# Message weights from PSUM, and fewer identity products, in a graph-attention block

## The chip, the cores and the metric

One core of a Trainium2 chip runs the whole program. The metric is the device time of one execution in microseconds (us), as the median over several runs.

## The reference, cut to what matters

The program is one block of a graph network: a layer norm, a graph attention layer plus a linear attention layer added to the input, then a mixture of two expert layers. What the change touches is the graph attention over 206250 edges sorted by their target node:

```python
h = (x @ W.T).reshape(n, H, D)                      # H = 8 heads of D = 32
alpha = leaky(a_src.h[src] + a_dst.h[dst] + sum(relu(edge_attr @ edge_W.T + b) * h[dst]))
amax = segment_max(alpha, dst)
ex = exp(alpha - amax[dst])
out = segment_sum(h[src] * ex[..., None], dst) / segment_sum(ex, dst)[dst]
```

For each edge there are 8 weights `ex`, one for each head, and each multiplies 32 values of the gathered source row. That product is the message.

## The kernel before

The kernel is written engine by engine: each engine has its own instruction list, and the lists meet at semaphores (`wait_ge` and `then_inc`).

The edges are cut into 110 groups of 1875, a group into 15 tiles of 125 edges (an edge for each partition). A tile's source rows are gathered by an indirect DMA that GpSimd (POOL) issues: `gathers`, L777, 15 of them for a group, in five pieces of three tiles. `Gr` holds the rows of two groups, and a piece of it may be overwritten once TensorE has added up that piece of two groups earlier (`f_agg`).

The other engines run a software pipeline in `step`, with eight slots `u` (two tiles in each, one in the last). In a step two groups are worked on:

- For group `gx` the edge scores: TensorE makes an edge encoding (L978) and the node values (L982), ScalarE applies relu (`encode`, L1205), VectorE multiplies (`product`, L1562) and adds up over each head (`add_up`, L1568).
- For group `gy = gx - 1` the softmax and the messages: VectorE adds the gathered part of the score (`scores`, L1576, the first instruction that waits for the group's gathers), then takes running maxima over runs of equal target nodes with scans and with transposes on TensorE (`scores_to_rows`, `ends_to_row`, `into_to_columns`, `maxima_to_edges`). `shift` (L1634) subtracts the maximum into `dsh`; ScalarE takes `exp` of `dsh` at slot 4 (L1241) and writes the 8 weights of every row into `Gr`, behind the 32 values of each head. VectorE's `messages` (L1641) multiplies the rows by these weights, one instruction for a piece, at slots 4 to 7 and after the last slot. TensorE's `add_messages` (L1028) sums each piece into the PSUM bank `sums` through a one-hot matrix `M` that ScalarE makes (`onehot`, L1212 and L1215). Pieces 0 to 2 are added at slots 5 to 7; pieces 3 and 4 at slots 0 and 1 of the next step (`late`).

`keep_busy` (L988) is a number of products of an identity matrix whose results nobody reads. They stand in front of TensorE's waits: four in `scores_to_rows`, seven in `maxima_to_edges`, four before piece 0 and two each before pieces 1 and 2 of `add_messages`, 19 for a group. `small` is one PSUM bank that takes the transposes in turn, and some of these unread products.

VectorE's list also has, in each step, one comparison that makes the one-hot matrix of the next group (`spread`, L1554), and one instruction for the row carried from group to group (`carried`, L1649).

Of the kernel before, what the change touches and what calls it, by code (L numbers as in the profile page):

```python
# [10 lines left out]
ALU = mybir.AluOpType  # L11
ACT = mybir.ActivationFunctionType
# [4 lines left out]
H, DH = 8, 32  # L17
T = 125
# [4 lines left out]
HB = DH + 1  # L23
# [3 lines left out]
J = 15  # L27
# [5 lines left out]
OWN = 3  # L33
U = (J + 1) // 2
VT = 3
VN = J // VT
# [25 lines left out]
def gps_block(nc, x, src, dst, edge_attr_3, L0_gnn_W, L0_gnn_a_src, L0_gnn_a_dst, L0_gnn_edge_W,  # L62
# [11 lines left out]
    with ExitStack() as ctx:  # L74
# [5 lines left out]
        def sem(name):  # L80
            return ctx.enter_context(nc.semaphore(name))
# [181 lines left out]
        dsh = place(T, [J * H])  # L263
# [134 lines left out]
        f_w = sem("f_w")  # L398
# [4 lines left out]
        def w_done(name, g):  # L403

            return len(MAX_STEPS) * g + len(MAX_STEPS) + MAX_STEPS.index(name) + 1

        f_copied = sem("f_copied")
        f_exp = sem("f_exp")
        f_fac, f_crow = sem("f_fac"), sem("f_crow")
        f_apart = sem("f_apart")  # L410
        f_v = sem("f_v")
# [29 lines left out]
        def pair_of(u):  # L441
            return range(2 * u, min(2 * u + 2, J))
# [383 lines left out]
        def _(pe):  # L826
# [139 lines left out]
            def in_groups():  # L966

                sums, small = bank[6], bank[7]
# [17 lines left out]
                def keep_busy(unread, times):  # L986
                    for _ in range(times):
                        pe.matmul(unread[:, :], identb[:, :], identb[:, :].unsqueeze(1).broadcast_to([K, 4, K]),  # L988
                                  start=True, stop=True)

                def scores_to_rows(gy):

                    pe.wait_ge(f_w, w_done("shift", gy) - len(MAX_STEPS))
                    keep_busy(small, 4)
                    pe.wait_ge(f_al, gy + 1)
                    pe.transpose(small[:, 0:T], alL[:, :, :].rearrange("p h k -> p (h k)"), ident[0:T, 0:T])  # L996
                    pe.wait_ge(f_w, w_done("least", gy))
                    pe.transpose(small[0:1, 384:384 + K], ends[:, 1:2], ident[:, :]).then_inc(f_C1, 1)
# [20 lines left out]
                def add_messages(gy, py, piece):  # L1019
                    if piece == 0:  # L1020
                        keep_busy(sums, 4)
                    elif piece < OWN:
                        pe.wait_ge(f_w, w_done("shift", gy))
                        keep_busy(small, 2)
                    pe.wait_ge(f_v, VN * gy + piece + 1)
                    pe.wait_ge(f_M, VN * gy + piece + 1)
                    for j in range(VT * piece, VT * piece + VT):
                        mm = pe.matmul(sums[:, 0:HD], M[:, py, j, :], Gr[:, py, j, 0:HD], start=(j == 0), stop=False)  # L1028
                    if piece == VN - 1:
                        pe.wait_ge(f_crow, gy + 1)  # L1030
                        mm = pe.matmul(sums[:, 0:HD], e0[:, :], crow[:, :], start=False, stop=True)  # L1031
                    mm.then_inc(f_agg, 1)
# [99 lines left out]
        def _(ac):  # L1132
# [54 lines left out]
            def in_groups():  # L1187
                sums, small = bank[6], bank[7]

                def breaks(gy):  # L1190
                    ac.wait_ge(f_w, w_done("bwd", gy))
                    ac.activation(any_new[:, 1:K + 1], small[0:1, 384:384 + K], ACT.Copy).then_inc(f_copied, 1)  # L1192

                def ends(gy):
                    ac.wait_ge(f_C2, gy + 1)
                    ac.activation(end_row.rearrange("p (h k) -> p h k", k=JR)[:, :, 1:JR],
                                  small[0:1, 128:128 + K].rearrange("p (h k) -> p h k", k=JR)[:, :, 0:J],
                                  ACT.Copy).then_inc(f_copied, 1)
                    ac.activation(head_row, small[0:1, 256:256 + K], ACT.Copy).then_inc(f_copied, 1)

                def encode(gx, u):
                    count = len(pair_of(u))
                    ac.wait_ge(f_enc, U * gx + u + 1 + 2 * U)
                    ac.wait_ge(f_prod, U * gx + u + 1)
                    ac.activation(er[:, u % 2, 0:count, :], encP[0:T, 0:count, 0:HD], ACT.Relu).then_inc(f_relu, 1)  # L1205

                def onehot(gx, px, b):

                    ac.wait_ge(f_agg, VN * gx + b + 1)
                    ac.sem_inc(s_passed, 1)  # L1210
                    for j in range(BT * b, BT * b + BT):
                        ac.activation(M[:, px, j, :], iota_w[:, :], ACT.Abs,  # L1212
                                      bias=col_loc[:, bass.ds(J * gx + j, 1)]).then_inc(f_apart, 1)
                    ac.wait_ge(f_apart, J * gx + BT * b + BT)
                    ac.activation(M[:, px, BT * b:BT * (b + 1), :], M[:, px, BT * b:BT * (b + 1), :], ACT.Relu,  # L1215
                                  bias=onescol[:, :], scale=-1.0).then_inc(f_M, 1)

                def next_sources(g, par):

                    ac.activation(src_g[:, par, :], col_src[:, bass.ds(J * g, J)], ACT.Copy).then_inc(f_src[par], 1)  # L1220

                def sums_out(g, par):
                    ac.wait_ge(f_agg, VN * g + 3 * VN)
                    ac.wait_ge(f_stored, g + 1)
                    ac.activation(Ps[:, par, :], sums[:, 0:HD], ACT.Copy).then_inc(f_P, 1)  # L1225

                def step(gx, px, kx, gy, py, ky, last=False, late=None):
                    for u in range(U):
                        if gx is not None and u:
                            encode(gx, u)  # L1230
                        if late is not None and u == 2:
                            sums_out(*late)
                        if gy is not None and u == 0:
                            breaks(gy)
                        if gy is not None and u == 1:
                            ends(gy)
                        if gy is not None and u == 4:
                            ac.wait_ge(f_w, w_done("clamp", gy))
                            ac.activation(c_fac[:, :], c_dif[:, :], ACT.Exp).then_inc(f_fac, 1)
                            ac.wait_ge(f_w, w_done("shift", gy))  # L1240
                            ac.activation(Gr[:, py, :, 0:HD].rearrange("p j (h b) -> p j h b", h=H)[:, :, :, DH:HB],  # L1241
                                          dsh[:, :].rearrange("p (j h) -> p j h", h=H).unsqueeze(3),
                                          ACT.Exp).then_inc(f_exp, 1)
                            if gx is not None and not last:
                                ac.wait_ge(f_G[py], 16 * J * ky + 16 * J)
                                next_sources(gy + 2, py)
                        if gx is not None and u >= U - BN:
                            onehot(gx, px, u - U + BN)
                    if gx is not None and not last:
                        encode(gx + 1, 0)  # L1250

                ac.wait_ge(f_colv, COLV)
                next_sources(0, 0)
                next_sources(1, 1)
                encode(0, 0)
                step(0, 0, 0, None, None, None)
                step(1, 1, 0, 0, 0, 0)
                step(2, 0, 1, 1, 1, 0, late=(0, 0))
                with ac.Fori(1, G // 2 - 1) as i:
                    step(2 * i + 1, 1, i, 2 * i, 0, i, late=(2 * i - 1, 1))  # L1260
                    step(2 * i + 2, 0, i + 1, 2 * i + 1, 1, i, late=(2 * i, 0))
                step(G - 1, 1, G // 2 - 1, G - 2, 0, G // 2 - 1, last=True, late=(G - 3, 1))
                step(None, None, None, G - 1, 1, G // 2 - 1, late=(G - 2, 0))
                step(None, None, None, None, None, None, late=(G - 1, 1))
# [64 lines left out]
        def _(ve):  # L1329
# [218 lines left out]
            def in_groups():  # L1548
                small = bank[7]
# [88 lines left out]
                def messages(gy, py, piece):  # L1638
                    ve.wait_ge(f_exp, gy + 1)
                    rows = Gr[:, py, VT * piece:VT * (piece + 1), 0:HD].rearrange("p j (h b) -> p j h b", h=H)  # L1640
                    ve.tensor_tensor(rows[:, :, :, 0:DH], rows[:, :, :, 0:DH],  # L1641
                                     rows[:, :, :, DH:HB].broadcast_to([T, VT, H, DH]), ALU.mult).then_inc(f_v, 1)

                def carried(gy):

# [283 lines left out]
```

## Time and profile before

| | |
|---|---|
| median of 3 runs | 3555.29 us (3545.92 to 3558.75) |
| the profiled execution's own time | 3556.73 us |
| its span (first to last instruction) | 3555.0 us |
| mean granted clock of TensorE | 0.898 of full speed |
| busy: TensorE, VectorE, GpSimd, ScalarE | 82%, 75%, 62%, 49% of the span |
| DMA traffic | 400.76 MB, mean 113 GB/s |

Busy shares are averages over the span. The group stage, which holds the change, is the stretch from about 450 to 3050 us; ahead of it come the node projections and the linear attention, behind it the expert layers. All engines work on the groups at once, so the bound of this stage is the engine or the loop that has no idle time in it.

### The profile page before, as it was taken

Reading aid. Unit: us, or ns where it says so; the run is one execution under the profiler, and the core shown is the slowest. Engines: PE = TensorE matmul, PEld = TensorE weight load, DVE = VectorE, ACT = ScalarE, POOL = GpSimd, SP = SyncE. Lnnn points to the kernel's source line nnn. Section 1 sums busy time; section 2 is a strip of 40 time slices with the busy share of each in tenths; the row PEclk is TensorE's granted clock in tenths of the full one; section 3 lists DMA queues with packets and bytes.
Section 4 is the critical chain, followed back from the end, with each engine's and each line's share of the span. In section 5 each row is a group of like instructions: output and inputs, shape, how many; then the busy total and the mean of one; then the engine's idle time right before and its main releaser. Section 6 shows DMA issues by size and latency. Waiting matters only on the chain.

```text
span 3555.0 us, 65074 instructions
## 1 busy us (share of the span) xinstructions
PE 2906.8 (82%) x12568; PEld 1855.2 (52%) x12568; DVE 2653.2 (75%) x5850; ACT 1737.2 (49%) x4377; POOL 2209.4 (62%) x1786
## 2 busy tenths in 40 slices
PE   3775488889888888888888888888888888279998
PEld 2564254455545544545544554554455544178887
DVE  6846588888888888878888888888888887634445
ACT  1322455555555555555555555555555555034443
POOL 1101588888888888888888888888888887300000
PEclk9967699988999899989999999999999999559999
DMA  5351555555555555554555555555555554300000
GB/s 128 117 148 39 138 129 133 131 126 134 131 130 129 129 132 126 132 131 126 131 132 128 133 132 132 127 133 132 129 132 132 132 127 110 80 24 18 17 17 20
DMA packets 388395, 400.76 MB, mean 113 GB/s; under 512 B 189978, under 2 KB 321637, under 8 KB 387929
## 3 DMA queue, kind: packets, MB, share of 16 engines
q0 software_dynamic: 211200, 226.32, 26.7%
q1 hardware_dynamic: 177169, 174.16, 18.3%
q14 instruction: 18, 0.15, 0.0%
q8 instruction: 8, 0.13, 0.0%
HBM read 348.04 MB, written 50.44 MB: 112 GB/s over the span
## 4 chain that ended last, share of the span: by engine, by line
PE 36%; POOL 18%; issue 16%; DVE 15%; DMA 9%; ACT 4%; DVEq 1%; SPq 1%; ACTq 0%; POOLq 0%
POOL shared L777 18%; PE bank L1028 10%; DMA shared<-node_table,src_g 8%; PE bank L988 4%; PE encP L978 3%; PE hdP L1117 2%; PE bank L1117 2%; DVE early L1568 2%; ACT early L1205 2%; PE encP L1106 2%; PE hdP L1106 2%; PE bank L1031 2%; PE hdP L982 2%; PE encP L920 1%; DVE early L1562 1%
## 5 line engine op out<-in xcount | busy, mean ns | idle before, releaser
L777 POOL DMA_INDIRECT shared<-node_table,src_g x1650 | 2134.2, 1293 | 533.0 <-issue 499.2
L1028 PE MATMUL bank<-shared 125*128 125x264 f32 x3300 | 921.5, 425 | 42.4 <-DVE shared L1641 42.3
L1562 DVE TENSOR_TENSOR early<-early,hdP 125x528 f32<-125x528 f32 x880 | 585.9, 666 | 302.2 <-ACT early L1205 301.3
L1028 PEld LDWEIGHTS bank<-shared 125*128 125x128 f32 x3300 | 667.8, 210 | 270.3 <-DVE shared L1641 133.6
L1205 ACT ACTIVATE early<-encP 125x528 f32<-125x528 f32 x880 | 507.4, 577 | 572.9 <-PE encP L978 571.3
L988 PE MATMUL bank<-identb 128*128 128x512 bf16 x2090 | 601.1, 412 | 0.4 <-ACT early L1225 0.4
L1568 DVE TENSOR_REDUCE early<-early 125x16 f32<-125x528 f32 x880 | 581.2, 661 | 0.0
L1212 ACT ACTIVATE shared<-iota_w,xnT 125x128 f32<-125x128 f32 x1650 | 536.3, 390 | 1.8
L1641 DVE TENSOR_TENSOR shared<-shared 125x768 f32<-125x768 f32 x550 | 521.3, 948 | 0.5 <-ACT shared L1241 0.5
L978 PE MATMUL encP<-WencP,xnT 21*125 21x264 bf16 x1650 | 376.7, 303 | 150.7 <-ACT early L1205 98.6
L982 PE MATMUL hdP<-xnT,MT_mem 126*125 126x264 bf16 x1650 | 389.2, 314 | 0.0
L1215 ACT ACTIVATE shared<-shared,onescol 125x384 f32<-125x384 f32 x550 | 338.4, 615 | 17.9
L978 PEld LDWEIGHTS encP<-WencP,xnT 21*125 21x125 bf16 x1650 | 170.8, 134 | 333.5 <-ACT early L1205 158.0
L1192 ACT ACTIVATE xnT<-bank 1x128 f32<-1x128 f32 x110 | 29.4, 268 | 592.5 <-DVE early L1600 592.5
L988 PEld LDWEIGHTS bank<-identb 128*128 128x128 bf16 x2090 | 215.1, 103 | 168.3 <-issue 42.3
L982 PEld LDWEIGHTS hdP<-xnT,MT_mem 126*125 126x125 bf16 x1650 | 166.1, 139 | 159.3 <-issue 145.8
L996 PE MATMUL bank<-ident,early 125*128 125x125 f32 x110 | 36.3, 330 | 146.6 <-DVE early L1578 144.9
L1576 DVE TENSOR_TENSOR early<-early,shared 125x120 f32<-125x120 f32 x110 | 31.0, 282 | 124.5 <-DMA shared<-node_table,src_g 122.8
L996 PEld LDWEIGHTS bank<-ident,early 125*128 125x128 f32 x110 | 15.3, 140 | 201.2 <-DVE early L1578 201.2
L1106 PE MATMUL encP<-xnT,shared 128*128 (+1 forms) x400 | 96.5, 384 | 20.7 <-ACT shared L1314 10.1
L741 POOL COPY xnT<-xnTs 128x250 f32 x50 | 19.9, 398 | 121.9 <-ACT xnTs L1142 121.9
L1106 PEld LDWEIGHTS encP<-xnT,shared 128*128 128x128 f32 x400 | 74.8, 192 | 38.3 <-ACT shared L1314 19.1
(299 smaller groups left out, 3187.7 us busy)
## 6 DMA issues: line engine op xcount, KB each, us to landing
xnT<-loc_table SPq DMA_DIRECT2D x110, 461.4 KB
xnT<-window_table SPq DMA_DIRECT2D x550, 65.0 KB
shared<-node_table,src_g POOLq DMA_INDIRECT x1650
state_table<-early SPq DMA_DIRECT2D x110, 132.0 KB
window_table<-early SPq DMA_DIRECT2D x50, 173.2 KB
early<-break_table SPq DMA_DIRECT2D x110, 62.5 KB
state_table<-MT_mem SPq DMA_DIRECT2D x1, 6188.0 KB
node_table<-early SPq DMA_DIRECT2D x50, 119.0 KB
```

Source lines behind the costliest of these rows:

```text
L777: po.indirect_dma_start(out=Gr[:, par, j, :], out_offset=None, in_=node_table, in_offset=bass.IndirectOffsetOnAxis(ap=src_g[:, par, j:j + ...
L978: mm = pe.matmul(encP[0:T, n, 0:HD], eaTg[0:ER, px, j * T:(j + 1) * T], WencP[0:ER, :], start=True, stop=True)
L982: mm = pe.matmul(hdP[0:T, 2 * (u % 2) + n, 0:HD], MT[:, px, j, :], win[:, px, j // BT, :], start=True, stop=True)
L988: pe.matmul(unread[:, :], identb[:, :], identb[:, :].unsqueeze(1).broadcast_to([K, 4, K]), start=True, stop=True)
L1028: mm = pe.matmul(sums[:, 0:HD], M[:, py, j, :], Gr[:, py, j, 0:HD], start=(j == 0), stop=False)
L1106: mm = pe.matmul(bank[j % 4][:, 0:CH], W1[:, n, k, f * K:(f + 1) * K], xnT[:, k:k + 1, bass.ds(c * CH, CH)].rearrange("p a e -> p (a e)"), ...
L1205: ac.activation(er[:, u % 2, 0:count, :], encP[0:T, 0:count, 0:HD], ACT.Relu).then_inc(f_relu, 1)
L1212: ac.activation(M[:, px, j, :], iota_w[:, :], ACT.Abs, bias=col_loc[:, bass.ds(J * gx + j, 1)]).then_inc(f_apart, 1)
L1215: ac.activation(M[:, px, BT * b:BT * (b + 1), :], M[:, px, BT * b:BT * (b + 1), :], ACT.Relu, bias=onescol[:, :], scale=-1.0).then_inc(f_M, 1)
L1562: ve.tensor_tensor(pr[:, u % 2, 0:count, :], er[:, u % 2, 0:count, :], hdP[0:T, 2 * (u % 2):2 * (u % 2) + count, 0:HD], ALU.mult).then_inc ...
L1568: ve.tensor_reduce(al[:, px, 2 * u:2 * u + count, :], pr[:, u % 2, 0:count, :].rearrange("p n (h b) -> p n h b", h=H), AX.X, ALU.add).then ...
L1641: ve.tensor_tensor(rows[:, :, :, 0:DH], rows[:, :, :, 0:DH], rows[:, :, :, DH:HB].broadcast_to([T, VT, H, DH]), ALU.mult).then_inc(f_v, 1)
```

## The change

ScalarE now takes the exponentials of a group twice. The first instruction writes them as 125 x 120 values into the PSUM bank `small`, columns 128 to 247, and raises `f_exp`. The second writes them into `Gr` as before and raises a new semaphore, `f_expg`. VectorE's five `messages` wait for `f_exp` and read the weights from PSUM; the rows still come from `Gr` in SBUF and the products go back there. TensorE waits for `f_expg` before it adds piece 0, since the copy in `Gr` is what sums the weights.

The unread products in front of pieces 1 and 2 (`keep_busy(small, 2)`, and the wait for `shift` with them) are taken out, so 15 for a group are left, at three waits. Before the four in `scores_to_rows`, which write over all of `small`, TensorE now waits until the five messages of the group before are made (`f_v`).

```diff
-        f_exp = sem("f_exp")
+        f_exp, f_expg = sem("f_exp"), sem("f_expg")
...
                 def scores_to_rows(gy):
                     pe.wait_ge(f_w, w_done("shift", gy) - len(MAX_STEPS))
+                    if not isinstance(gy, int) or gy:
+                        pe.wait_ge(f_v, VN * gy)
                     keep_busy(small, 4)
...
                     if piece == 0:
                         keep_busy(sums, 4)
-                    elif piece < OWN:
-                        pe.wait_ge(f_w, w_done("shift", gy))
-                        keep_busy(small, 2)
+                        pe.wait_ge(f_expg, gy + 1)
...
                             ac.wait_ge(f_w, w_done("shift", gy))
+                            ac.activation(small[0:T, 128:128 + J * H], dsh[:, :], ACT.Exp).then_inc(f_exp, 1)
                             ac.activation(Gr[:, py, :, 0:HD].rearrange("p j (h b) -> p j h b", h=H)[:, :, :, DH:HB],
                                           dsh[:, :].rearrange("p (j h) -> p j h", h=H).unsqueeze(3),
-                                          ACT.Exp).then_inc(f_exp, 1)
+                                          ACT.Exp).then_inc(f_expg, 1)
...
+                    weights = small[0:T, 128 + VT * H * piece:128 + VT * H * (piece + 1)]
                     ve.tensor_tensor(rows[:, :, :, 0:DH], rows[:, :, :, 0:DH],
-                                     rows[:, :, :, DH:HB].broadcast_to([T, VT, H, DH]), ALU.mult).then_inc(f_v, 1)
+                                     weights.rearrange("p (j h) -> p j h", h=H).unsqueeze(3)
+                                     .broadcast_to([T, VT, H, DH]), ALU.mult).then_inc(f_v, 1)
```

## Rows read from the trace of the kernel before

**Rows 1.** The page: busy time by engine; the chain of waits, by line.
```profile
PE 2906.8 (82%) x12568; PEld 1855.2 (52%) x12568; DVE 2653.2 (75%) x5850; ACT 1737.2 (49%) x4377; POOL 2209.4 (62%) x1786
...
POOL shared L777 18%; PE bank L1028 10%; DMA shared<-node_table,src_g 8%; PE bank L988 4%; PE encP L978 3%; PE hdP L1117 2%; PE bank L1117 2%; DVE early L1568 2%; ACT early L1205 2%; PE encP L1106 2%; PE hdP L1106 2%; PE bank L1031 2%; PE hdP L982 2%; PE encP L920 1%; DVE early L1562 1%
```

**Rows 2.** Groups of instructions, 480 to 3013 us: count | busy, mean ns | idle before.
```profile
L777 POOL DMA_INDIRECT shared<-node_table,src_g x1586 | 2051.9, 1294 | 483.1 <-issue 455.4 <-PE bank L1031 14.9 <-PE bank L1028 11.3
...
L1562 DVE TENSOR_TENSOR early<-early,hdP 125x528 f32<-125x528 f32 x741 | 518.4, 700 | 276.2 <-ACT early L1205 276.2
...
L1641 DVE TENSOR_TENSOR shared<-shared 125x768 f32<-125x768 f32 x528 | 500.7, 948 | 0.0
...
L1241 ACT ACTIVATE shared<-early 125x120 f32<-125x120 f32 x106 | 43.1, 407 | 0.0
...
L1634 DVE TENSOR_TENSOR early<-early,bank 125x120 f32<-125x120 f32 x106 | 36.6, 345 | 5.1 <-PE bank L1017 5.1
```

**Rows 3.** Waits, same stretch: total us, times, longest.
```profile
DVE early L1576 <- DMA shared<-node_table,src_g: 118.1, 70, 3.9
```

**Rows 4.** POOL's timeline, the first and the last of 1586 gathers.
```profile
480.44 1.21 POOL L777 DMA_INDIRECT shared<-node_table,src_g  x1 [0.30 <-issue]
...
3013.89 1.59 POOL L777 DMA_INDIRECT shared<-node_table,src_g  x1 [0.30 <-issue]
```

**Rows 5.** Timeline of all engines at 1503, 1522 and 1529 us: start, duration, what.
```profile
1503.04 0.70 DVE L1562 TENSOR_TENSOR early<-early,hdP 125x528 f32<-125x528 f32 x1 [1.10 <-ACT early L1205]
1503.33 1.21 POOL L777 DMA_INDIRECT shared<-node_table,src_g  x1 [0.30 <-issue]
...
1504.28 0.95 DVE L1641 TENSOR_TENSOR shared<-shared 125x768 f32<-125x768 f32 x1
...
1504.85 1.46 POOL L777 DMA_INDIRECT shared<-node_table,src_g  x1 [0.30 <-issue]
...
1521.46 0.59 ACT L1205 ACTIVATE early<-encP 125x528 f32<-125x528 f32 x1
...
1522.37 0.68 DVE L1562 TENSOR_TENSOR early<-early,hdP 125x528 f32<-125x528 f32 x1
...
1523.59 0.94 DVE L1641 TENSOR_TENSOR shared<-shared 125x768 f32<-125x768 f32 x1
...
1523.83 1.79 POOL L777 DMA_INDIRECT shared<-node_table,src_g  x1 [0.30 <-issue]
...
1525.92 1.21 POOL L777 DMA_INDIRECT shared<-node_table,src_g  x1 [0.31 <-issue]
1525.96 0.95 DVE L1641 TENSOR_TENSOR shared<-shared 125x768 f32<-125x768 f32 x1
...
1529.30 0.95 DVE L1641 TENSOR_TENSOR shared<-shared 125x768 f32<-125x768 f32 x1
```

**Rows 6.** VectorE's timeline: the first instruction that needs a group's gathers.
```profile
716.28 0.28 DVE L1576 TENSOR_TENSOR early<-early,shared 125x120 f32<-125x120 f32 x1 [2.13 <-DMA shared<-node_table,src_g]
741.68 0.26 DVE L1576 TENSOR_TENSOR early<-early,shared 125x120 f32<-125x120 f32 x1
763.38 0.28 DVE L1576 TENSOR_TENSOR early<-early,shared 125x120 f32<-125x120 f32 x1
787.94 0.28 DVE L1576 TENSOR_TENSOR early<-early,shared 125x120 f32<-125x120 f32 x1 [2.19 <-DMA shared<-node_table,src_g]
```

**Rows 7.** Busy us in two stretches of 24 us; after POOL the granted clock.
```profile
720.00:744.00 24.00, 23.04 (x84) 12.87 (x83) 19.20 (x40) 12.30 (x33) 19.16 (x16) 0.73 0.54 127
744.00:768.00 24.00, 21.38 (x99) 12.72 (x100) 21.22 (x45) 14.06 (x38) 19.69 (x15) 1.00 0.53 134
```

**Rows 8.** TensorE's timeline around a wait for the scores.
```profile
1528.08 2.83 PE L1028 MATMUL bank<-shared 125*128 125x264 f32 x12
1530.74 1.03 PE L988 MATMUL bank<-identb 128*128 128x512 bf16 x4
1534.02 0.32 PE L996 MATMUL bank<-ident,early 125*128 125x125 f32 x1 [2.25 <-DVE early L1578]
```

## The prediction

> **What bounds the kernel now.** I read the page first. By busy share TensorE leads with 82% and GpSimd (POOL) has only 62%, while the chain of waits names the gathers, L777, as its largest line [rows 1]. Shares over the span mislead here, since POOL works in the group stage alone. So I cut that stage out. From 480 to 3013 us POOL has 1586 gathers of 1294 ns each, 2052 us in 2533, and 455 of the 483 us of idle time ahead of them are "issue" [rows 2], a fixed step of 0.30 us between two gathers that each of them shows, the few named after TensorE too (483.1 / 1586) [rows 2, 4, 5]. POOL waits for nobody. From the first to the last of the 1586 starts [rows 4] it is 2533.45 us over 1585 steps, 1.598 us each, or 23.98 us for a group's 15. POOL is the bound of the stage, and the others only have to keep up.
>
> How far are they from it? VectorE's L1576 is the first instruction that needs a group's gathers. It waits for their DMA 70 times, 118.1 us in all [rows 3], so about two groups in three find VectorE early. With TensorE's clock at full rate and no such wait, one L1576 follows the other after 21.70 us (741.68 to 763.38, clock 1.00) [rows 6, 7]. When the clock is granted less (0.73 in the stretch ahead) a group takes 25.40 us [rows 6, 7]. The loop of VectorE, ScalarE and TensorE thus has 2.3 us a group to spare at full clock, and none in a group with a low clock; POOL's lead evens that out.
>
> Why does a gather take 1294 ns? The timeline answers. An undisturbed one takes 1.21 us, and it does so with the product L1562 running across its start (1503.33), an instruction that reads one operand from PSUM and one from SBUF [rows 5]. A gather that starts while a message, L1641, is running is longer: message 1523.59 to 1524.53, gather from 1523.83, 1.79 us; message 1504.28 to 1505.23, gather from 1504.85, 1.46 us [rows 5]. Both gathers lose what is left of the message at their start, less about 0.12 us (0.70 left, 0.58 lost; 0.38 left, 0.25 lost). A message that begins after the gather has started costs nothing: 1525.92, 1.21 us [rows 5]. So a gather needs something, very early, that a message holds until its end. A message has both its inputs in SBUF; L1562, whose second input is in PSUM, holds nothing.
>
> I went through the 1586 gathers of [rows 4] with VectorE's timeline beside them. Their time above 1.21 us is 132 us (as 84 ns a gather in [rows 2] gives). 222 that started under a message hold 104 us of it, the comparison L1554 holds 17 us, and small VectorE instructions the rest.
>
> **The change, part by part.** *Messages read their weights from PSUM.* They become an instruction of L1562's kind, one input from SBUF and one from PSUM, and should no longer hold up a gather. POOL loses 104 us. What stays is 15 x (1.21 + 0.305) = 22.73 us a group, and 28 us over 105.7 groups, 0.26, from the other instructions: 22.99 in place of 23.98. The bounds: nothing, if the reading of PSUM holds the gather too; 132 us, if the new phase of gathers and VectorE misses L1554 as well.
>
> *What a message costs VectorE.* At 948 ns for 768 values against 700 ns for 528 [rows 2], the line through both kinds is 248 ns for 240 values, 1.03 ns each: both have the same fixed part, about 0.15 us, whether the second input is in SBUF or in PSUM. So I take 948 ns again. No row shows an input of PSUM that is read 32 times over. The nearest that speaks against it is L1634, with a strided input of PSUM: 345 ns for 120 values, where L1576 takes 0.28 us with both in SBUF [rows 2, 6], 0.065 us more. As a fixed price that is 0.33 us a group for five messages; per value, 0.065 / 120 x 768 = 0.42 us a message, 2.1 us a group. The first is below the 1.29 us that are left between 21.70 and 22.99 and changes nothing; the second is a rival. A gain is excluded but for some ns, since the 768 values are to be gone through either way. Here the Trainium skill speaks against the change: "VectorE: DVE Perf Modes", on the TRN2 errata, gives an operand of PSUM 62 cycles more of fixed cost than one of SBUF, which I estimate at 65 ns a message, 0.32 us a group. The products L1562 do not show it; by the page VectorE's loop would be 22.02 us and POOL still the bound, so the sum would be the same.
>
> *The second exponential.* One more ScalarE instruction of L1241's kind, 407 ns [rows 2], a group; the one that writes PSUM has no row, and I take the same, between nothing and 0.41. Behind it on ScalarE stand the source indices, a one-hot piece and the relu of slot 5 (1521.46), whose product on VectorE starts 0.91 us later (1522.37), some 0.3 us after the relu's end [rows 5]. So that cover takes most of it and at most 0.1 to 0.4 us reaches VectorE's loop, less than the 1.29 us left. The one wait on `f_expg` is over before the first message is made, a message being twice as long.
>
> *The identity products.* Four of 19 go, about 0.26 us each (four in 1.03 us [rows 8]), some 1 us of TensorE a group. They ran while TensorE would have waited for the next message, so I count nothing. The new wait on `f_v` stands behind pieces 2 and 3 on TensorE, whose twelve products begin at 1528.08 and end near 1530.7, when the unread ones start [rows 8]; piece 4's message ends at 1530.25 [rows 5], so half a microsecond is left, less what TensorE gains by the two products taken out. Behind that wait are the four unread products and the transposes of the scores, which wait for VectorE anyway (2.25 us at 1534.02 [rows 8]). Nothing again; without this cover it is the rest of one message, under 1 us, in the loop that has 1.29 to spare.
>
> *The sum.* 105.7 groups x (23.98 - 22.99) = 104 us. The profiled execution took 3556.7 us, 1.4 above the median of the runs shown and 1.7 above its span: 3556.7 - 104 = 3453 us.
>
> **The rivals.** *The other engines' loop becomes the bound.* For it: only 1.29 us are left, and a low clock takes 3.7 us in a group. From 716.28 to 787.94 three groups took 71.66 us, of which 2.19 was waiting for gathers: 23.16 us a group [rows 6]; with the whole second exponential 23.57. Against it: low clocks there follow waits for gathers (2.13 us at 716.28), and a loop that is behind no longer waits. The gain is 0.41 to 0.82 us a group, 43 to 87 us: 3470 to 3514, middle 3492.
>
> *Messages from PSUM are dearer.* At 0.42 us each the loop is 21.70 + 2.1 = 23.8, with the second exponential 24.2, no better than POOL today: 3535 to 3580, about 3557. It decides from some 0.26 us a message on (1.29 / 5). Against it stand the equal fixed parts of L1562 and L1641.
>
> *The change does not free the gathers.* If a read of PSUM and SBUF together still held them, POOL would stay at 23.98: 3557. L1562 at 1503.04 speaks against it.
>
> *Slower: the clock.* Fewer unread products leave TensorE idle while it waits for pieces 1 and 2, on top of the 2.25 us ahead of the scores. If more groups get the low clock, each takes 25.40 in place of 21.70. This decides from 61% of such groups (0.61 x 25.40 + 0.39 x 21.70 = 23.96); at three in four the mean is 24.48, 0.5 above now, 53 us: 3610. Against it: each of these gaps is at most what two such products took, 0.5 us, between longer ones, and a shorter wait for gathers takes back up to 1 us of the idle time.
>
> **How the numbers follow.** The forecast has 0.72, the loop as bound 0.13, dear messages 0.05, gathers not freed 0.04, the clock 0.06. The time is the forecast's, 3453. Its own range is 3425 (all 132 us) to 3475. The range given, 3425 to 3505, adds most of the first rival and leaves the other three outside. Faster by over 0.5% (18 us, about what a measurement of this kernel can tell from no change) holds the forecast, the first rival and a little of the dear messages: 0.86. Within it, 0.07, from gathers not freed and dear messages; slower 0.07, the clock and the worst of dear messages.
>
> **What would show it.** In the profile after: L777's mean near 1.23 us in place of 1294 ns, gathers of 1.21 us that start under a message, L1641 near 950 ns, POOL's idle still only "issue", and some 23.0 us from group to group. L1576 should still wait for gathers in many groups, by about 1 us. The prediction is wrong if L777 stays at 1.29, if POOL shows real waits for TensorE (then the loop is the bound), if L1641 is over 1.2 us, or if the granted clock falls well under the 0.898 of before.

## The result, and the profile after

| | before | changed |
|---|---|---|
| median | 3550.61 us (4 runs, 3545.32 to 3558.75) | 3448.87 us (4 runs, 3447.38 to 3450.90) |
| ratio | | 0.9712 (0.9689 to 0.9735, 95%) |
| the profiled execution's own time | 3556.73 us | 3449.88 us |
| mean granted clock | 0.898 | 0.909 |

The change takes 2.9% off: 102 us between the medians, 107 us between the two profiled executions. The forecast was 3453 us.

The groups of instructions of the changed kernel, 480 to 2910 us (count | busy us, mean ns | idle time ahead of them), answer to [rows 2]. Line numbers have moved: the product is L1563 now, the message L1643, the two exponentials L1241 and L1242, the comparison L1555, the first instruction that needs a group's gathers L1577.

```profile
L777 POOL DMA_INDIRECT shared<-node_table,src_g x1585 | 1949.2, 1230 | 482.7 <-issue 430.7 <-PE bank L1028 21.9 <-ACT src_g L1220 15.8
...
L1563 DVE TENSOR_TENSOR early<-early,hdP 125x528 f32<-125x528 f32 x741 | 518.4, 700 | 235.9 <-ACT early L1205 235.2
...
L1643 DVE TENSOR_TENSOR shared<-shared,bank 125x768 f32<-125x768 f32 x528 | 498.3, 944 | 0.0
...
L1555 DVE TENSOR_SCALAR MT_mem<-xnT,iota_n 126x1875 bf16<-126x1875 bf16 x105 | 78.4, 747 | 0.0
...
L1242 ACT ACTIVATE shared<-early 125x120 f32<-125x120 f32 x106 | 42.3, 399 | 0.0
...
L1241 ACT ACTIVATE bank<-early 125x120 f32<-125x120 f32 x106 | 28.6, 270 | 0.0
```

A gather went from 1294 to 1230 ns, and the idle time ahead of one is still 482.7 / 1585 = 0.305 us. So POOL still waits for nobody: what the row names after TensorE and ScalarE is the same fixed step, in which another engine's event happened to fall. Busy and idle time over the count times 15 is POOL's pace for a group, and the one number to read in every run below: (2051.9 + 483.1) / 1586 x 15 = 23.98 us before, (1949.2 + 482.7) / 1585 x 15 = 23.01 us now. The difference over 105.7 groups is 102 us of the 107; the other 5 lie outside this stretch.

The timeline of the changed kernel around 1504 us shows why, as [rows 5] did (start, duration, what):

```profile
1504.57 0.94 DVE L1643 TENSOR_TENSOR shared<-shared,bank 125x768 f32<-125x768 f32 x1
...
1504.81 1.21 POOL L777 DMA_INDIRECT shared<-node_table,src_g  x1 [0.30 <-issue]
...
1510.27 0.95 DVE L1643 TENSOR_TENSOR shared<-shared,bank 125x768 f32<-125x768 f32 x1
1510.87 1.21 POOL L777 DMA_INDIRECT shared<-node_table,src_g  x1 [0.30 <-issue]
```

Both gathers start in the middle of a message and take 1.21 us all the same. Before, a gather that started 0.24 us into a message took 1.79 [rows 5].

VectorE's waits for gathers are rarer and shorter, 46.9 us in 44 waits in place of 118.1 in 70 [rows 3], from the same stretch's waits (total us, times, longest):

```profile
DVE early L1577 <- DMA shared<-node_table,src_g: 46.9, 44, 1.7
...
POOL shared L777 <- PE bank L1028: 21.9, 72, 0.3
```

From group to group VectorE's loop still swings, as in [rows 6]: here 22.85 us with a wait of 1.01 in it, then 25.46 with no wait, then 21.68 (start, duration, wait):

```profile
1463.84 0.27 DVE L1577 TENSOR_TENSOR early<-early,shared 125x120 f32<-125x120 f32 x1
1486.69 0.28 DVE L1577 TENSOR_TENSOR early<-early,shared 125x120 f32<-125x120 f32 x1 [1.01 <-DMA shared<-node_table,src_g]
1512.15 0.26 DVE L1577 TENSOR_TENSOR early<-early,shared 125x120 f32<-125x120 f32 x1
1533.83 0.27 DVE L1577 TENSOR_TENSOR early<-early,shared 125x120 f32<-125x120 f32 x1
```

The clock goes with it, as in [rows 7] (length, busy us and instructions of TensorE, its weight loads, VectorE, ScalarE and POOL, then the granted clock, of which the two levels are 0.5 and 1.0 of full speed; 0.79 is a mean over both):

```profile
1488.00:1512.00 24.00, 22.01 (x82) 12.29 (x82) 18.65 (x37) 13.27 (x36) 19.30 (x16) 0.79 0.51 130
1512.00:1536.00 24.00, 20.24 (x93) 11.25 (x91) 21.81 (x50) 13.57 (x37) 19.13 (x17) 1.00 0.56 136
```

On TensorE the new wait costs next to nothing, though it is over only just in time. Piece 4's message ends at 1511.22 (1510.27 above). The weight loads (PEld) of the products ahead of it end at 1511.26, and those of the unread products start at 1511.29, so the wait can have cost 0.03 us at most. This answers to [rows 8]:

```profile
1508.62 3.06 PE L1028 MATMUL bank<-shared 125*128 125x264 f32 x12
...
1510.07 1.19 PEld L1028 LDWEIGHTS bank<-shared 125*128 125x128 f32 x6 [0.37 <-DVE shared L1643]
...
1511.29 0.75 PEld L988 LDWEIGHTS bank<-identb 128*128 128x128 bf16 x4
1511.51 1.03 PE L988 MATMUL bank<-identb 128*128 128x512 bf16 x4
...
1512.87 0.32 PE L998 MATMUL bank<-ident,early 125*128 125x125 f32 x1 [0.33 <-DVE early L1579]
```

### The profile page after: what moved, and what is told of

The parts are those of the page before. It is cut to its first block, busy times and chain, and to the rows that moved or that the text cites. A ratio compares the mean times of both kernels' runs of the same rounds, so it can differ in the third digit from the quotient of the medians.

```text
span 3448.1 us, 64307 instructions
## 1 busy us (share of the span) xinstructions
PE 2808.5 (81%) x12128; PEld 1772.2 (51%) x12128; DVE 2659.3 (77%) x5850; ACT 1743.9 (51%) x4487; POOL 2102.9 (61%) x1786
## 4 chain that ended last, share of the span: by engine, by line
PE 34%; DVE 22%; issue 17%; POOL 11%; DMA 7%; ACT 5%; DVEq 1%; SPq 1%; ACTq 0%; POOLq 0%
POOL shared L777 11%; PE bank L1028 9%; DMA shared<-node_table,src_g 5%; DVE early L1569 4%; DVE shared L1643 3%; PE encP L978 3%; PE bank L988 3%; DVE early L1563 3%; ACT early L1205 3%; PE hdP L1117 2%; PE bank L1117 2%; PE encP L1106 2%; PE hdP L1106 2%; PE bank L1031 2%; PE encP L920 1%
## 5 line engine op out<-in xcount | busy, mean ns | idle before, releaser
L777 POOL DMA_INDIRECT shared<-node_table,src_g x1650 | 2029.0, 1230 | 533.4 <-issue 474.5
L1563 DVE TENSOR_TENSOR early<-early,hdP 125x528 f32<-125x528 f32 x880 | 585.6, 665 | 269.1 <-ACT early L1205 267.8
L1028 PEld LDWEIGHTS bank<-shared 125*128 125x128 f32 x3300 | 619.2, 201 | 311.8 <-DVE shared L1643 210.6
L1643 DVE TENSOR_TENSOR shared<-shared,bank 125x768 f32<-125x768 f32 x550 | 518.8, 944 | 0.3 <-ACT bank L1241 0.3
L988 PE MATMUL bank<-identb 128*128 128x512 bf16 x1650 | 460.8, 414 | 0.4 <-ACT early L1225 0.4
L988 PEld LDWEIGHTS bank<-identb 128*128 128x128 bf16 x1650 | 170.6, 103 | 161.1 <-issue 36.0
L1106 PE MATMUL hdP<-xnT,shared 128*128 (+1 forms) x400 | 92.5, 373 | 0.0
L1117 PE MATMUL hdP<-shared 128*125 128x256 f32 x416 | 91.9, 379 | 0.0
```

The costliest lines, as they stand in the source:

```text
L777: po.indirect_dma_start(out=Gr[:, par, j, :], out_offset=None, in_=node_table, in_offset=bass.IndirectOffsetOnAxis(ap=src_g[:, par, j:j + ...
L1106: mm = pe.matmul(bank[j % 4][:, 0:CH], W1[:, n, k, f * K:(f + 1) * K], xnT[:, k:k + 1, bass.ds(c * CH, CH)].rearrange("p a e -> p (a e)"), ...
L1563: ve.tensor_tensor(pr[:, u % 2, 0:count, :], er[:, u % 2, 0:count, :], hdP[0:T, 2 * (u % 2):2 * (u % 2) + count, 0:HD], ALU.mult).then_inc ...
L1643: ve.tensor_tensor(rows[:, :, :, 0:DH], rows[:, :, :, 0:DH], weights.rearrange("p (j h) -> p j h", h=H).unsqueeze(3) .broadcast_to([T, VT, ...
```

## The experiments

The ratios are to the kernel before, which took 3551.0 to 3551.6 us (median) alongside these runs. In the diffs, lines with a minus are the changed kernel's.

### 1. One operand put back

```diff
-                    ve.wait_ge(f_exp, gy + 1)
+                    ve.wait_ge(f_expg, gy + 1)
                     rows = Gr[:, py, VT * piece:VT * (piece + 1), 0:HD].rearrange("p j (h b) -> p j h b", h=H)
-                    weights = small[0:T, 128 + VT * H * piece:128 + VT * H * (piece + 1)]
                     ve.tensor_tensor(rows[:, :, :, 0:DH], rows[:, :, :, 0:DH],
-                                     weights.rearrange("p (j h) -> p j h", h=H).unsqueeze(3)
-                                     .broadcast_to([T, VT, H, DH]), ALU.mult).then_inc(f_v, 1)
+                                     rows[:, :, :, DH:HB].broadcast_to([T, VT, H, DH]), ALU.mult).then_inc(f_v, 1)
```

> The changed kernel with one operand put back: the five messages read their weights from the rows in SBUF again (and wait for the second exponential); both exponentials and the 15 products at three waits stay. Hold theory (a message with two SBUF inputs holds up a gather that starts under it): a gather's mean goes back to about 1.29 us, 23.98 us a group, 3550 us, give or take 15. Products theory (the gain came from the four products taken off TensorE): stays at 3449 us with gathers of 1.23 us.

Measured: 3548.03 us, ratio 0.9988 (0.9979 to 0.9998). With everything else of the change in place, all of the gain but some 3 us is gone. The groups of this run, 480 to 2900 us:

```profile
L777 POOL DMA_INDIRECT shared<-node_table,src_g x1520 | 1957.6, 1288 | 463.2 <-issue 419.3 <-PE bank L1031 24.4 <-PE bank L1028 14.3
...
L1642 DVE TENSOR_TENSOR shared<-shared 125x768 f32<-125x768 f32 x505 | 479.1, 949 | 0.0
```

The gathers are back at 1288 ns, 23.89 us a group. The messages show no idle time ahead of them (0.0), so it isn't the wait for the later exponential that costs. Where the message's second input lies is the cause; the message itself costs VectorE the same, 949 ns here and 944 above.

### 2. Four identity products put back

```diff
                         keep_busy(sums, 4)
                         pe.wait_ge(f_expg, gy + 1)
+                    elif piece == 2:
+                        keep_busy(hdP[:, 3, :], 4)
```

> The changed kernel with four identity products put back, in front of piece 2 and into a PSUM bank that is unused there, so 19 for a group again. Hold theory: TensorE's 1 us a group is not on the path that sets the end, 3449 us within 0.5%, gathers 1.23 us. Products theory: most of the 100 us are given back, 3500 us or more.

Measured: 3447.36 us, ratio 0.9704 (0.9688 to 0.9720), the same as the changed kernel. The four products taken out gave nothing and cost nothing that these runs can tell; this half of the change has no part in the 107 us.

### 3. No identity products at all

```diff
-                    for _ in range(times):
+                    for _ in range(0):
```

> The changed kernel without any identity product (their results are read by nobody). Hold theory with the clock as it is in the trace: gathers stay at 1.23 us, but TensorE idles more, the granted clock falls in more groups, and past 61% of groups at 25.4 us the loop of the other engines is the bound: between 3449 us (clock holds) and 3600 us; I expect some 3520 us with a granted clock near 0.8. Products theory (fewer products are faster): under 3440 us.

Measured: 3549.66 us, ratio 0.9994 (0.9985 to 1.0004), 30 us more than I expected. The gathers are as free as in the changed kernel, yet all of the gain is lost in another way. Groups, and POOL's waits, 480 to 2900 us:

```profile
L777 POOL DMA_INDIRECT shared<-node_table,src_g x1520 | 1852.0, 1218 | 568.9 <-issue 419.4 <-PE bank L1028 120.3 <-PE bank L1031 24.7
```
```profile
POOL shared L777 <- PE bank L1028: 120.3, 80, 1.5
```

Here POOL does wait for TensorE's sums: 80 times, up to 1.5 us at a time, where the changed kernel shows 0.3. Of these 120.3 us the fixed step of 0.30 us is in each, so some 96 us are waiting. Busy time in the stretch, with the granted clock after POOL's, for the changed kernel and for this one:

```profile
480.00:2910.00 2430.00, 2082.06 (x8874) 1186.14 (x8872) 2087.68 (x4330) 1407.50 (x3808) 1947.57 (x1585) 0.94 0.55 136
```
```profile
480.00:2900.00 2420.00, 1878.74 (x6994) 1123.05 (x6993) 1984.90 (x4159) 1343.76 (x3642) 1851.41 (x1520) 0.79 0.53 131
```

The clock fell from 0.94 to 0.79 in the stage, and the loop of the other engines now sets the pace: one L1577 after the other without any wait for gathers, 23.9 us apart (1316.90, 1340.83):

```profile
1316.90 0.27 DVE L1577 TENSOR_TENSOR early<-early,shared 125x120 f32<-125x120 f32 x1
1340.83 0.27 DVE L1577 TENSOR_TENSOR early<-early,shared 125x120 f32<-125x120 f32 x1
```

So the rival on the clock was a real mechanism, only not at 15 products, where the mean in the stage is 0.94.

### 4. One gather fewer

```diff
-                    for j in range(VT * piece, VT * piece + VT):
+                    for j in range(VT * piece, min(VT * piece + VT, J - 1)):
```

(this is one line of the edit; the waits count 14 gathers, and the fifteenth tile's rows are zeroed once and never gathered)

> The changed kernel with 14 gathers for a group in place of 15; the rows of the fifteenth tile are set to zero once and never gathered, so its messages are wrong data of the same size. If POOL is still the bound after the change, its share falls to 14 x 1.534 = 21.5 us a group, and the loop of the other engines shows itself: by its own pace in the changed kernel (22.58 us a group without the waits for gathers) 3402 us, by its pace at full clock (21.7 us) 3310 us; I expect it near 3340 us with POOL waiting for TensorE. If the other engines' loop is already the bound: 3449 us, no change.

Measured: 3364.97 us (3357.13 to 3375.02), ratio 0.9469 (0.9446 to 0.9492). POOL was still the bound after the change, since taking work off it alone takes 84 us more, if 25 less than I expected. And it is the bound by little, as the groups of this run (480 to 2850 us) show, with POOL's waits behind them:

```profile
L777 POOL DMA_INDIRECT shared<-node_table,src_g x1487 | 1816.7, 1222 | 537.5 <-issue 436.6 <-PE bank L1030 95.4 <-ACT src_g L1222 4.6
...
L1557 DVE TENSOR_SCALAR MT_mem<-xnT,iota_n 126x1875 bf16<-126x1875 bf16 x106 | 91.7, 866 | 0.0
```
```profile
POOL shared L777 <- PE bank L1030: 95.4, 84, 2.0
```

POOL now waits for TensorE, up to 2.0 us, VectorE's waits for gathers are gone, and the pace is (1816.7 + 537.5) / 1487 x 14 = 22.16 us a group. That is the pace of the other engines when they wait for no gathers: between the 21.7 that I took for full clock and the 22.57 that they ran at in the changed kernel (23.01 less 46.9 us of waits in 105 groups).

### 5. Which messages hold the gathers

Three kernels read the weights from PSUM for some of the messages only. The edit, for messages 0 and 1 in SBUF (the others have `piece != 1` and `piece > 1` in the condition):

```diff
-                    weights = small[0:T, 128 + VT * H * piece:128 + VT * H * (piece + 1)]
+                    if piece < 2:
+                        ve.wait_ge(f_expg, gy + 1)
+                        weights = rows[:, :, :, DH:HB]
+                    else:
+                        weights = small[0:T, 128 + VT * H * piece:128 + VT * H * (piece + 1)]
+                        weights = weights.rearrange("p (j h) -> p j h", h=H).unsqueeze(3)
                     ve.tensor_tensor(rows[:, :, :, 0:DH], rows[:, :, :, 0:DH],
-                                     weights.rearrange("p (j h) -> p j h", h=H).unsqueeze(3)
-                                     .broadcast_to([T, VT, H, DH]), ALU.mult).then_inc(f_v, 1)
+                                     weights.broadcast_to([T, VT, H, DH]), ALU.mult).then_inc(f_v, 1)
```

> The changed kernel with messages 0 and 1 reading their weights from SBUF and messages 2 to 4 from PSUM. Hold theory: the loss is a matter of how many messages can hold a gather, two fifths of 104 us come back, about 3490 us (3470 to 3510, since it also hangs on where the gathers fall), gather mean about 1.255 us. Products theory: no difference, 3449 us.

> The changed kernel with message 1 alone reading its weights from PSUM and the four others reading them from SBUF. In the trace of before, gathers lost 47 us under message 1, 14, 17 and 27 under messages 0, 2 and 3 and nothing under message 4; with messages 0 and 1 in SBUF 60 us came back. Hold theory, each message by what it holds: some 47 us of the 100 are kept, 3500 us (3480 to 3525, since the gathers after it shift). If every message counts alike, one fifth is kept: 3529 us.

> The changed kernel with messages 0 and 1 reading their weights from PSUM and 2 to 4 from SBUF, the mirror of the run with two of five in SBUF. Message 1 alone in PSUM kept next to nothing, the 104 us lost having gone over to messages 0, 2 and 3. If what a message holds is its own (the sums under each in the trace of before): 60 us kept, 3490 us. If every message that can hold counts alike, 0.2 us a group each: two fifths kept, 3509 us. If the phase decides, so that the gathers move under the messages that are left: well under two fifths kept, 3525 us or more. In all three L777's mean has to go with the time: 1.24, 1.26 or over 1.27 us.

| messages with weights from PSUM | measured | ratio (95%) | of 102 us kept |
|---|---|---|---|
| 2, 3, 4 | 3508.08 us | 0.9870 (0.9853 to 0.9886) | 43 |
| 0, 1 | 3520.25 us | 0.9907 (0.9883 to 0.9931) | 31 |
| 1 | 3545.19 us | 0.9985 (0.9976 to 0.9995) | 6 |

Messages 2 to 4 came out inside the range given (3470 to 3510 us), near its upper end. Message 1 alone missed both of its figures, 3500 and 3529 us. Messages 0 and 1 came out between equal shares (3509 us) and the phase (3525 us or more), and the gathers' mean of 1273 ns is what the phase was to give. The gathers' groups, for 2 to 4, for 0 and 1, and for 1 alone:

```profile
L777 POOL DMA_INDIRECT shared<-node_table,src_g x1541 | 1950.8, 1266 | 469.5 <-issue 410.8 <-PE bank L1028 21.6 <-ACT src_g L1220 19.5
```
```profile
L777 POOL DMA_INDIRECT shared<-node_table,src_g x1503 | 1912.9, 1273 | 458.0 <-issue 420.2 <-PE bank L1031 14.6 <-PE bank L1028 14.0
```
```profile
L777 POOL DMA_INDIRECT shared<-node_table,src_g x1490 | 1918.3, 1287 | 453.8 <-issue 400.5 <-PE bank L1028 33.2 <-ACT src_g L1220 13.4
```

The paces are 23.56, 23.66 and 23.88 us a group, and the times follow them. The run with messages 0 and 1 in PSUM has both kinds side by side:

```profile
1505.19 0.94 DVE L1648 TENSOR_TENSOR shared<-shared,bank 125x768 f32<-125x768 f32 x1
1505.43 1.21 POOL L777 DMA_INDIRECT shared<-node_table,src_g  x1 [0.30 <-issue]
...
1509.70 0.95 DVE L1648 TENSOR_TENSOR shared<-shared 125x768 f32<-125x768 f32 x1
1509.98 1.74 POOL L777 DMA_INDIRECT shared<-node_table,src_g  x1 [0.30 <-issue]
```

A gather 0.24 us into a message with its weights in PSUM takes 1.21 us; one 0.28 us into a message with both inputs in SBUF takes 1.74. The mechanism holds instruction by instruction. What a single message is worth does not: with message 1 freed, the 47 us that gathers had lost under it came back under the others. In that run they lost 34, 31 and 40 us under messages 0, 2 and 3 (14, 17 and 27 before), counted gather by gather as in the prediction. A gather that isn't held starts the next ones earlier, and these then fall under other messages: 57 in place of 22 started under message 0 and 76 in place of 60 under message 2, and the 86 (of 106 before) under message 3 started earlier in it. Neither "each by what it holds in the trace" nor "all alike" foretold the three. I did not find a rule that does; of the four sets tried, only all five freed gave what the sum says.

### 6. The rest of the hold

> The changed kernel with the comparison that makes the next one-hot matrix cut into three instructions of a third of the values each, 0.31 us by the first row's fixed part, 0.2 us more on VectorE in all. Hold theory: this comparison holds 20 of the 31 us that gathers still lose; a gather that starts under a third of it waits for that third alone, so 10 to 15 us come back, 3435 us. If a gather waits for the whole row of such instructions: 3449 us or, by VectorE's longer loop, up to 3460 us.

> The changed kernel with the comparison cut into five in place of three. Cut into three it was 3429 us, and gathers lost 13 us in place of 31. Hold theory: POOL has at most 8 to 10 us left to win, and VectorE pays 0.3 us a group more, which its loop of 22.15 us (as 14 gathers showed) can bear: 3420 to 3430 us. If VectorE's loop is the bound by then: 3435 us or more, with POOL waiting for TensorE.

The edit (in three; in five the same with `J // 5`):

```diff
-                    ve.tensor_scalar(MT[:, px, :, :].rearrange("p j e -> p (j e)"), locB[:, px, :], iota_n[:, :], None,
-                                     ALU.is_equal).then_inc(f_MT, 1)
+                    for part in range(3):
+                        js = slice(J // 3 * part, J // 3 * (part + 1))
+                        es = slice(J // 3 * T * part, J // 3 * T * (part + 1))
+                        ins = ve.tensor_scalar(MT[:, px, js, :].rearrange("p j e -> p (j e)"), locB[:, px, es],
+                                               iota_n[:, :], None, ALU.is_equal)
+                    ins.then_inc(f_MT, 1)
```

Measured: in three 3428.61 us, ratio 0.9655 (0.9639 to 0.9671); in five 3437.49 us, 0.9675 (0.9658 to 0.9692). Groups of the two, 480 to 2850 us:

```profile
L777 POOL DMA_INDIRECT shared<-node_table,src_g x1555 | 1896.7, 1220 | 474.2 <-issue 410.7 <-PE bank L1028 36.9 <-ACT src_g L1220 14.3
...
L1558 DVE TENSOR_SCALAR MT_mem<-xnT,iota_n 126x625 bf16<-126x625 bf16 x312 | 115.3, 426 | 0.0
```
```profile
L777 POOL DMA_INDIRECT shared<-node_table,src_g x1553 | 1898.7, 1223 | 473.0 <-issue 430.4 <-PE bank L1028 22.5 <-ACT src_g L1220 12.2
...
L1558 DVE TENSOR_SCALAR MT_mem<-xnT,iota_n 126x375 bf16<-126x375 bf16 x515 | 149.9, 358 | 0.0
```

In three, gathers are at 1220 ns and POOL's pace at 22.87 us: the comparison was the larger part of what was still lost, and a gather need not wait for a row of such instructions, only for one. Gather by gather, 15 us are lost in place of 31, and 4 of them to the comparison. A piece took 426 ns on average, not the 0.31 us expected. This version is faster than both kernels, by 20 us against the changed one; the two intervals, both against the kernel before, don't overlap. In five the median is 9 us higher, outside the 3420 to 3430 us expected, but the intervals of the two overlap. POOL shows no real wait there either (0.3 us at most); its gathers are at 1223 ns, pace 22.91, and lose 20 us, most of them under small VectorE instructions. By POOL's pace the two should be 4 us apart, and the profiles can't explain the rest: the profiled execution in three is the slowest of its four (3439.37 us, the others 3427.97 to 3429.21), 0.7 us from the one in five (3440.08). VectorE's waits for gathers are down to 13.8 us in five, so its loop has little room left; that the 9 us come from there is not shown.

## Why the prediction was right

**The bound.** POOL's steady pace was read right, from a busy share of 62% over the span. The 14 gathers show it from the other side.

**The hold.** The step that carried the sum, that a gather started under a message waits for its end and that an operand in PSUM ends this, is shown by the one operand put back (3548 us) and by the pairs of rows. The whole trace of the kernel before bears it out: of 248 gathers that started under a message, with no comparison behind it, each lost what was left of the message less 0.12 us (or nothing), within 0.02 us; of 206 that had already started when a message began, with no comparison near, none lost more than 0.01. 22.99 us a group was forecast and 23.01 measured; a gather was to take some 1.23 us and takes 1230 ns. What other instructions still hold was put at 0.26 us a group and is 15 x 20 ns = 0.30. That this came out so near is partly luck: the comparison's part grew from 17 to 28 us, and that of the small instructions fell from 11 to 3.

**The 104 us.** 107 were measured between the profiled executions, 102 of them in POOL's pace. The sum was right since all five messages change at once, and only some 10 us of what they held went over to the comparison. Split over the messages (47 us under message 1), as I did before the runs of experiment 5, it foretells nothing.

**What a message costs.** 944 ns against 948: the line through L1562 and L1641 was the right guide. The Trainium skill's 62 cycles more for an operand of PSUM ("VectorE: DVE Perf Modes", on the TRN2 errata) do not appear in a two-input instruction here, and neither does the strided read's 0.065 us (L1634).

**The second exponential.** Two instructions of 270 and 399 ns (L1241 writes PSUM, L1242 the rows) in place of one of 407: 0.26 us more on ScalarE, inside the bounds. The Trainium skill says that ScalarE writes PSUM faster than SBUF ("PSUM — Partial Sum Buffer", Specifications (TRN2)); this trace agrees as far as it goes, with 270 against 399 ns for the same 120 values, but the addresses in the rows are strided and those in PSUM are not, and no run here tells the two apart.

**The identity products.** Counted at nothing, and worth nothing when put back (3447 us). The wait on `f_v` was counted at nothing too, and costs next to nothing by the rows of TensorE above; but of the half microsecond seen before between message and unread products, less what the products taken out give, only 0.07 us are left, from the message's end (1511.22) to the first weight load (1511.29).

**The margin** is the term that was mis-sized. I put the other engines' loop at 21.70 us, a group right after a slow one, and so 1.29 us under POOL's new pace. With 14 gathers it runs at 22.16, which makes the margin 0.85. In the changed kernel itself it is smaller still: 46.9 us of waits over 105 groups are 0.45 us a group (1.07 us where there is one, as forecast). It did not matter for the sum, since POOL kept the bound, but the first rival stood nearer than its 0.13 says. Without the identity products it did take the bound, through the clock.

## What to carry to other kernels

When gathers issued by GpSimd set the pace, look at each gather's duration beside VectorE's timeline: the excess over the shortest one points to the VectorE instructions that hold it. Moving one of two SBUF inputs of such an instruction to PSUM costs VectorE nothing here and frees the gathers, but a freed place moves the phase of all that follows: one of five freed gave 6 us of 102, three gave 43. And before an engine's idle-time filler is taken out, see which part of it is left: four of 19 unread products were worth nothing, and the other 15 were worth 100 us.

## What was not expected of the hardware

The hold goes both ways. With 14 gathers the comparison L1557 took 866 ns on average in place of 714 before, and the timeline shows it under a gather that was there first:

```profile
1521.62 1.21 POOL L777 DMA_INDIRECT shared<-node_table,src_g  x1 [0.30 <-issue]
1522.22 1.06 DVE L1557 TENSOR_SCALAR MT_mem<-xnT,iota_n 126x1875 bf16<-126x1875 bf16 x1
```

The gather ends at 1522.83, 0.61 us into the comparison, which takes 1.06 us in place of 0.71. It is no single case: 69 of the 106 comparisons of this run took over 0.8 us, and 14 of 105 in the changed kernel. All of these began when 0.39 to 0.68 us of a gather were left, and none that began then went unheld. The messages never show this (942 to 949 ns on average in every run, none over 1.01 us).

A comparison that begins earlier under a gather isn't held, and holds the gather instead, though this had started before it. In the changed kernel:

```profile
510.74 1.54 POOL L777 DMA_INDIRECT shared<-node_table,src_g  x1 [0.30 <-issue]
511.23 0.70 DVE L1555 TENSOR_SCALAR MT_mem<-xnT,iota_n 126x1875 bf16<-126x1875 bf16 x1
```

The gather takes 0.33 us too long. 27 gathers of that run lost 7.5 us so, which with 20 us of gathers that started under a comparison makes the 28 of the 31 us that are still lost. So a message holds a gather at its start alone, and a comparison in its middle too. What in the gather does so was not tried.
